# Moving the tail of image 0's convolution and its routing out of the dense experts and in between image 1's stages

### What does this kernel compute?

```python
x = x + L0_conv(ln_c(x))                       # attention
t = t + L0_ffn(ln_t(t))                        # out = tokens + sum_e combine[:, e] * expert_e(tokens)
x = x + L1_conv(ln_c(x))                       # below
t = t + L1_ffn(ln_t(t))                        # top 2 of 16: silu(x w1) * (x w2) @ w3

# L1_conv
h = einsum('bchw,oc->bohw', x, conv1_w) + conv1_b      # 128 -> 32 channels
h = group_norm(h, gn1_g, gn1_b)
y = conv3d(h, w1m);  y2 = conv2d(h, w2m, groups=32)    # the taps
z = relu(group_norm(y + y2, gnm_g, gnm_b))
z = einsum('bchw,oc->bohw', z, conv2_w) + conv2_b      # 32 -> 128 channels
z = relu(group_norm(z, gn2_g, gn2_b))
return z + res                                         # res is the block's input, ln_c(x)
```

### What was edited?

The phases inside the dense steps are spaced differently; only the first half of image 0's conv2 stays in them. The second half, its group norm, its output and `XZ`, and image 0's layer norm for the routing, its transposes and logits stand behind the dense steps, in between image 1's stages: the routing of image 0 between taps 24 and 25 of image 1, its choice behind the taps, and its slots behind image 1's middle group norm. All six groups of `XL` of image 0 are normalized on ScalarE instead of three. `RJ` becomes the end of `RS`.

```diff
--- before.py
+++ after.py
@@ -232,17 +232,16 @@
             (33, ("RX", 1)), *every(28, 4, groups("AN", "LR", 0, 1))])
         order += [("LN", "XL", 0)]
         order += beside("D", half + DLAG, DN + DLAG, [
-            (52, ("SQ", "XL", 0)), (52, ("LV", "XL", 0)), *every(53, .5, groups("LT", "XL", 0)), *every(54, .5, groups("XG", 0)),
-            *every(57, 2, groups("AN", "XL", 0)), (58, ("XC", 0)), (59, ("XCE", 0)), (59, ("GN", "XC", 0)), (61, ("GS", "XC", 0)), (63, ("GQ", "XC", 0)),
-            (65, ("XCH", 0)), *every(66, .5, taps(0, 0, 54)), (75, ("GN", "XM", 0)), (77, ("GS", "XM", 0)), (79, ("GQ", "XM", 0)), (81, ("XMH", 0)),
-            *every(82, .5, [("XU", 0, n) for n in range(8)]), (86, ("GN", "XU", 0)), (89, ("GS", "XU", 0)), (91, ("GQ", "XU", 0)),
-            *every(93, .5, groups("XUH", 0)), *every(94, .5, groups("XZ", 0)), (97, ("LN", "LR", 1, 0)), (98, ("SQ", "LR", 1, 0)),
-            (98, ("LV", "LR", 1, 0)), *every(98, .34, groups("LT", "LR", 1, 0))])
-        order += [*normed("XL", 1), *groups("RT", 1, 0), *groups("XG", 1), ("LG", 1, 0), ("RC", 1, 0, 0), ("RE", 1, 0), ("XC", 1), ("RC", 1, 0, 1),
-                  ("XCE", 1), ("RC", 1, 0, 2), ("GN", "XC", 1), ("GS", "XC", 1), ("GQ", "XC", 1), ("XCH", 1), *groups("AN", "XL", 1),
-                  *taps(1, 0, 18), *choice(1, 0, 3, 6), ("RP", 0), *taps(1, 18, 54), ("RS", 0), ("GN", "XM", 1), ("GS", "XM", 1), ("GQ", "XM", 1), ("XMH", 1),
-                  ("RJ", 0), *[("XU", 1, n) for n in range(8)], ("GN", "XU", 1), ("GS", "XU", 1), ("GQ", "XU", 1), *groups("XUH", 1), *groups("XZ", 1),
-                  *routing(1, 1), *choice(1, 1, 1, 6), ("RP", 1), ("RS", 1), ("RJ", 1),
+            (52, ("SQ", "XL", 0)), (52, ("LV", "XL", 0)), *every(53, 1, groups("LT", "XL", 0)), *every(54, 1, groups("XG", 0)),
+            *every(56, 2, groups("AN", "XL", 0)), (61, ("XC", 0)), (62, ("XCE", 0)), (62, ("GN", "XC", 0)), (65, ("GS", "XC", 0)), (67, ("GQ", "XC", 0)),
+            (69, ("XCH", 0)), *every(71, 1, taps(0, 0, 54)), (89, ("GN", "XM", 0)), (91, ("GS", "XM", 0)), (93, ("GQ", "XM", 0)), (95, ("XMH", 0)),
+            *every(96, 1, [("XU", 0, n) for n in range(4)])])
+        order += [*normed("XL", 1), *[("XU", 0, n) for n in range(4, 8)], ("GN", "XU", 0), *groups("XG", 1), ("GS", "XU", 0), ("GQ", "XU", 0),
+                  ("XC", 1), ("XCE", 1), ("GN", "XC", 1), ("GS", "XC", 1), ("GQ", "XC", 1), ("XCH", 1), *groups("XUH", 0),
+                  *taps(1, 0, 9), *groups("XZ", 0), *groups("AN", "XL", 1), *taps(1, 9, 24), *routing(1, 0), *taps(1, 24, 54),
+                  *choice(1, 0, 1, 6), ("GN", "XM", 1), ("GS", "XM", 1), ("RP", 0), ("GQ", "XM", 1), ("XMH", 1), ("RS", 0),
+                  *[("XU", 1, n) for n in range(8)], ("GN", "XU", 1), ("GS", "XU", 1), ("GQ", "XU", 1), *groups("XUH", 1), *groups("XZ", 1),
+                  *routing(1, 1), *choice(1, 1, 1, 6), ("RP", 1), ("RS", 1),
                   *[("M", b) for b in range(NB)], *[("F", b) for b in range(NB)]]
 
         group_no = {ph: k for k, ph in enumerate(ph for ph in order if ph[0] in ("LNA", "YA", "RT", "LG", "RX", "XG", "XZ"))}
@@ -261,7 +260,7 @@
         def on_act(*ph):
 
             *ln, g = ph
-            return ln[0] in ("LNA", "LR", "XL") and not (g % 2 == 0 and tuple(ln) in (("LNA", 0), ("LNA", 1), ("XL", 0), ("XL", 1), ("LR", 1, 0), ("LR", 1, 1)))
+            return ln[0] in ("LNA", "LR", "XL") and not (g % 2 == 0 and tuple(ln) in (("LNA", 0), ("LNA", 1), ("XL", 1), ("LR", 1, 0), ("LR", 1, 1)))
 
         lt_of = {k: [ph[1:] for ph in order if ph[0] == "LT" and on_act(*ph[1:]) == k] for k in (False, True)}
 
@@ -1313,8 +1312,6 @@
                         link(ins)
                 ins.then_inc(S(f"routed{b}"), 1)
 
-            def tile_experts(b):
-                E, en = EX[1], RS[:, 3, 0:EX[1]]
                 jh = J // 2
                 ej = EJ[:, 0:E * jh].rearrange("p (j e) -> p j e", e=E)
                 for hh in range(2):
@@ -1416,7 +1413,7 @@
             def group_norm(name, b):
                 {"XC": conv1, "XM": conv_mid, "XU": conv2}[name](b)
 
-            run(PRE=prepare, ST=first_stats, LN=layer_norm, LV=coefficients, LT=normalize, KE=keys, EDGE=edges, A=lambda n: attend(att, n), YA=attended, YS=attended_stats, RC=choose, RX=comb_rows, D=dense, RS=slots, RJ=tile_experts, M=moe,
+            run(PRE=prepare, ST=first_stats, LN=layer_norm, LV=coefficients, LT=normalize, KE=keys, EDGE=edges, A=lambda n: attend(att, n), YA=attended, YS=attended_stats, RC=choose, RX=comb_rows, D=dense, RS=slots, M=moe,
                 GN=group_norm, XZ=conv_sum, F=combine)
```

### Where does the old version spend its time?

The page is one execution under the profiler, slowest core; times in us unless marked ns, Lnnn a source line. Parts: engine busy times, 40 slices in busy tenths (PEclk is TensorE's granted clock), DMA queues, the critical chain, the costliest instruction groups (busy, mean ns, idle before and its releaser), DMA issues.

```text
span 718.4 us, 16000 instructions
## 1 busy us (share of the span) xinstructions
PE 555.1 (77%) x5352; PEld 462.5 (64%) x5353; DVE 356.8 (50%) x1049; ACT 354.6 (49%) x836; POOL 422.9 (59%) x484
## 2 busy tenths in 40 slices
PE   0487889779789999999998459756269999999900
PEld 0365767667468777677766347535169999999900
DVE  5867887854600523310226554362765555555523
ACT  1656778884754444631356720034136665666500
POOL 5587789755075687652344300774067777777771
PEclk9999999988989899999999658955579999999955
DMA  9342222211266364221177000112023333333536
GB/s 351 89 127 78 74 75 80 70 49 52 67 232 216 98 215 140 90 89 45 44 248 227 1 0 1 45 53 67 0 72 98 96 96 97 97 97 94 198 115 212
DMA packets 58319, 75.30 MB, mean 105 GB/s; under 512 B 9390, under 2 KB 48518, under 8 KB 57454
## 3 DMA queue, kind: packets, MB, share of 16 engines
q1 hardware_dynamic: 50894, 60.49, 26.8%
q0 software_dynamic: 5632, 11.62, 4.8%
q10 hardware_dynamic: 1728, 2.36, 0.9%
HBM read 57.96 MB, written 23.81 MB: 114 GB/s over the span
## 4 chain that ended last, share of the span: by engine, by line
PE 60%; DVE 13%; POOL 10%; issue 7%; ACT 7%; DMA 2%; SPq 0%; POOLq 0%; DVEq 0%; ACTq 0%
PE bank L798 13%; PE bank L743 9%; PE bank L760 8%; PE bank L859 8%; PE bank L809 7%; PE bank L720 3%; PE bank L318 3%; POOL gathered_or_att L568 3%; POOL padded_or_w L559 3%; DVE ln_stats L1089 2%; POOL returned L638 2%; POOL gathered_or_att L577 2%; DVE normed L1121 2%; PE bank L789 2%; PE bank L758 1%
## 5 line engine op out<-in xcount | busy, mean ns | idle before, releaser
L603 POOL TENSOR_TENSOR padded_or_w<-padded_or_w,gathered_or_att 128x384 f32<-128x384 f32 x96 | 95.4, 1000 | 95.1 <-ACT padded_or_w L977 94.8
L619 POOL DMA_INDIRECT sorted_x<-normed,slot x72 | 70.8, 983 | 89.6 <-DVE slot L1311 68.4
L638 POOL DMA_INDIRECT returned<-gathered_or_att,home_of_slot x104 | 102.7, 987 | 31.7 <-issue 23.2
L977 ACT ACTIVATE padded_or_w<-bank,moe_b 128x384 f32<-128x384 f32 x96 | 55.2, 579 | 95.8 <-PE bank L743 95.5
L760 PEld LDWEIGHTS bank<-moe_or_conv,padded_or_w 128*128 128x128 f32 x576 | 80.9, 198 | 29.9 <-issue 9.1
L760 PE MATMUL bank<-moe_or_conv,padded_or_w 128*128 128x128 f32 x576 | 83.5, 283 | 0.0
L743 PE MATMUL bank<-chan_major,moe_or_conv 128*128 128x384 f32 x192 | 82.0, 512 | 1.6 <-ACT padded_or_w L977 1.6
L991 ACT ACTIVATE att_or_moe<-bank 128x256 f32<-128x256 f32 x104 | 39.9, 383 | 60.7 <-PE bank L798 60.2
L1342 DVE TENSOR_TENSOR att_or_moe<-att_or_moe,bank 128x256 f32<-128x256 f32 x104 | 43.7, 420 | 49.5 <-PE bank L809 26.5
L798 PE MATMUL bank<-att_or_moe,chan_major 128*128 128x128 f32 x416 | 56.4, 280 | 11.0 <-DVE chan_major L1334 11.0
L658 PE MATMUL bank<-padded_or_w 64*64 64x64 f32 x1152 | 48.6, 237 | 20.6 <-issue 14.8
(11 more groups left out here) (178 smaller groups left out, 1119.2 us busy)
## 6 DMA issues: line engine op xcount, KB each, us to landing
gathered_or_att<-combine SPq DMA_DIRECT2D x24, 768.0 KB, 4.1
padded_or_w<-windows SPq DMA_DIRECT2D x192, 48.0 KB, 1.9
sorted_x<-in_pad_rows SPq DMA_DIRECT2D x26, 260.0 KB, 7.2
padded_or_w<-sorted_x SPq DMA_DIRECT2D x26, 260.0 KB
padded_or_w<-in_moe_w SPq DMA_DIRECT2D x8, 512.0 KB, 5.5
residual<-in_x_tok SPq DMA_DIRECT2D x2, 1152.0 KB, 6.3
qy<-returned SPq DMA_DIRECT2D x6, 384.0 KB, 6.8
out<-residual ACTq DMA_DIRECT2D x12, 192.0 KB, 2.1
```

What stands on the lines that cost most here:

```text
L603: nc.gpsimd.tensor_tensor(HB[n % DRING], HB[n % DRING], GB_[k % 3][:, n % 4, :], ALU.mult).then_inc(S("gated"), 1)
L619: nc.gpsimd.indirect_dma_start(xs_dram[b], bass.IndirectOffsetOnAxis(ap=POS[b][:, k, t:t + 1], axis=0), TNR[b][:, t, :], None).then_inc(S( ...
L638: nc.gpsimd.indirect_dma_start(yt_dram[b], bass.IndirectOffsetOnAxis(ap=HOMES[b][:, j:j + 1], axis=0), YR[k * RING + j % RING], None).then ...
L977: nc.scalar.activation(HB[n % DRING], banks[HBANK[n % 2]][:, 0:DG], ACT.Gelu, bias=B1C[:, e:e + 1]).then_inc(S("gelu"), 1)
```

### How fast was the old version?

| what | value |
|---|---|
| measured time | 718.16 us (717.31 to 720.21, 3 runs) |
| profiled execution: its time, its span | 720.21 us, 718.4 us |
| busy: PE, DVE, ACT, POOL | 555.1, 356.8, 354.6, 422.9 us |
| share of the chain that ended last: PE, DVE, POOL, issue, ACT | 60%, 13%, 10%, 7%, 7% |
| 360 to 375 us: PE busy | 14.34 of 15 us, granted clock 1.00 |
| 395 to 405 us: PE busy | 1.07 of 10 us, granted clock 0.61 |
| 419 to 430 us: PE busy | 2.45 of 11 us, granted clock 0.50 |
| 430 to 460 us (image 1's taps): PE busy | 29.74 of 30 us, granted clock 0.92 |
| 465 to 527 us | granted clock 0.50 to 0.53 |
| first sparse expert matmuls | 527.22 us |

### Faster or slower?

The edit cost 0.55% of the run time.

The changed kernel takes 722.69 us (median of 12 runs, 718.48 to 727.03) beside 717.88 us for the kernel before (12 runs, 713.74 to 723.41). The ratio is 1.0055, 95% interval 1.0033 to 1.0078 (an estimate from more executions than these; the quotient of the two medians is 1.0067). The ratios leave out executions over 1.5% above the fastest of their own kernel: one of the changed kernel, and three of the ten in experiment 4. The profiled execution took 722.22 us; its span is 720.4 us.

The account below looks back on a forecast made before the run. TensorE was to bound the dense steps up to 392.9 us, then a chain of short steps up to the sparse experts at 527 us. -5 - 12.5 + 12 + 3.4 gave about -2 us: 716 us, 709 to 722.

Parts of the forecast that it names:

- TensorE bounds the dense steps, they end near 388 us: Dense steps: TensorE loses half of conv2 and the conv sum's transposes, about 5 us; end near 388 us; -5 in the sum.
- Dense end to first tap in 25 us: Dense end to image 1's first tap: 25 us in place of 37.4, first tap near 413 us; -12.5 in the sum.
- 12 us back: Between image 1's taps: conv sum 6 to 7 us, routing transposes 3 and logits 4 us at full clock; +12.
- way to the slower side: Image 1's taps: TensorE waits for VectorE's layer norm, clock falls to half, some 7 us added, 723 us; slower 0.22.
- Slots and tile experts add 3.4 us: Between middle group norm and conv2 statistics: slots 7.1 us, tile experts 3.4 us on VectorE, gap 7.1 us; +3.4.
- Image 0's scatter just fits: Before the sparse experts: scatter ends about 54 us behind the middle norm, sparse experts begin 63 to 66 us behind it.
- The sparse part stays as it is: Sparse experts, at 527 us in the kernel before: the sparse part itself unchanged, no term in the sum.

Follow-up runs that it names:

- experiment 4: Against the changed kernel: two image 1 taps behind each group of image 0's conv sum, image 0's routing behind tap 33, not 24; 716.89 us, ratio 0.9959 (0.9929 to 0.9990).

### Why was the prediction wrong?

The prediction said 716 us (709 to 722), about 2 us faster; the kernel takes 722.69 us, 4 us slower by the ratio of 1.0055, and 3.0 us slower in the trace counted from the first rearranged step. The main cause of the outcome: the change does bring the first tap of image 1 forward, by 17.9 us on that count, but 15.9 us come back between the first and the last tap, where the moved work now stands and TensorE's clock falls to half behind two pieces of it, and 3.4 us more come back behind them, where slots and tile experts of image 0 hold up VectorE. Another 1.5 us come in the sparse part. With the 8 instructions of the tile experts moved to where VectorE waits for logits, and nothing else, the kernel took 718.63 us beside 719.04 us before, ratio 1.0008 (0.9982 to 1.0034), and its first sparse expert matmul came 3.2 us sooner, so that step alone is as large as the loss. With that edit, image 0's middle group norm earlier and the waits in the conv sum filled with taps, it took 716.22 us beside 720.74 us, ratio 0.9943.

In the prediction's terms: it added -5, -12.5, +12 and +3.4 to -2 us. The trace has -2.6, -15.3, +15.9 and +3.4, and +1.5 for the sparse part, together +3.0. So two terms were too hopeful by 3.9 and 2.4 us, one was too cautious by 2.8 us, and one, 1.5 us, was put at nothing.

Step by step:

- **TensorE bounds the dense steps, they end near 388 us: too hopeful by 2.4 us.** They ended at 389.3 us in an execution that was 0.96 us ahead. The gain was 2.6 us, not 5. The work did leave, but what the prediction did not cost is the clock in the last steps. The middle norm of image 0 stood too close to the end: ScalarE had to change tables twice for one root, then do two waiting GELUs (the experts' activation), and only then the norm's output, and TensorE stood for 1.55 us. Timeline of ACT, kernel after:

```profile
376.63 1.28 ACT L1020 ACT_TABLE_LOAD   x1
377.92 0.20 ACT L1020 ACTIVATE gn_values<-gn_values 128x1 f32<-128x1 f32 x1
378.14 1.28 ACT L976 ACT_TABLE_LOAD   x1
379.44 1.05 ACT L976 ACTIVATE padded_or_w<-bank,moe_b 128x384 f32<-128x384 f32 x2
380.38 1.08 ACT L1046 ACTIVATE conv_mid<-bank,gn_values 128x288 f32<-128x288 f32 x2
```

  Behind that wait the clock was 0.50 from 384 us on, and six matmuls took 1.65 us in place of 0.94. With the middle norm nine steps earlier (and the taps ahead of it closer together) the wait was gone, the clock stayed up and the dense end came 4.7 us sooner; that kernel took 720.71 us, ratio 1.0023 (0.9991 to 1.0056), for 2.9 us of the gain went to image 0's logits, which took 7.12 us there. The Trainium skill, page "ScalarE: Activation LUTs", section "What ACT_TABLE_LOAD costs", gives about 1283 ns for one load and about 1380 ns of drain with it, 2.66 us in all for a switch. The trace has 1.28 us for the load but no drain: the first load started 0.02 us behind the activation ahead of it, and the root between the two loads 0.01 us behind the first.

- **Dense end to first tap in 25 us: right in kind, 3 us too cautious.** It took 22.1 us in place of 37.4.

- **"12 us back" between the taps: the step that failed most, 15.9 us.** The parts of moved work were about as forecast: the conv sum took 5.2 us (forecast 6 to 7), the routing's transposes with their evacuations 4.0 us (3), the logits 4.2 us (4). The forecast parts add up to 13 to 14 us and entered the sum as 12. What was left out is what becomes of the taps themselves: the prediction took the clock as up and had its fall only as its way to the slower side. Image 1's taps were busy for 32.8 us in place of 29.0, and were granted 0.87 of full clock over the stretch in place of 0.92. The two lines, of the kernel before and of the kernel after, from the view of groups for the stretch of these taps:

```profile
L859 PE MATMUL bank<-moe_or_conv,toeplitz 128*128 128x288 f32 x108 | 29.0, 431 | 3.0 <-ACT moe_or_conv L1040 3.0
```

```profile
L858 PE MATMUL bank<-moe_or_conv,toeplitz 128*128 128x288 f32 x108 | 32.8, 470 | 3.0 <-ACT moe_or_conv L1039 3.0
```

  That the taps start from a low clock is not new, for the kernel before started them at 0.50 too. New are two falls behind moved work. In stretches (length, busy time and instructions of PE, PEld, DVE, ACT, POOL, granted clock, DMA share, GB/s), first two of the kernel before, then the conv sum, what follows it, the logits, and what follows them in the kernel after:

```profile
435.00:437.00 2.00, 2.00 (x10) 1.54 (x9) 0.00 (x0) 0.00 (x0) 0.00 (x0) 1.00 0.00 0
442.30:445.00 2.70, 2.70 (x12) 2.08 (x11) 2.22 (x7) 0.00 (x0) 0.00 (x0) 1.00 0.00 0
```

```profile
418.40:423.60 5.20, 2.82 (x19) 1.96 (x18) 4.44 (x16) 0.00 (x0) 0.00 (x0) 0.98 0.00 0
423.60:426.00 2.40, 2.40 (x7) 1.73 (x6) 2.33 (x10) 0.00 (x0) 0.00 (x0) 0.50 0.00 0
436.50:440.60 4.10, 4.08 (x37) 4.10 (x37) 0.00 (x0) 1.23 (x1) 0.00 (x0) 0.98 0.02 4
440.60:443.00 2.40, 2.40 (x6) 1.82 (x7) 1.63 (x4) 0.71 (x2) 0.00 (x0) 0.50 0.00 0
```

  The 90 tap matmuls (two to a tap) behind the two cuts took 25.6 us; at the pace of the kernel before behind its own cut (72 in 17.8 us) they would have taken 22.2. These 3.4 us are most of the 3.8, and the 3.8 are nearly the whole of this step's miss. (13.4 us of moved work and 3.8 us, less 1.0 us for the two prefix matmuls that stood between the taps before and now stand behind them, make 16.2 us; measured are 15.9, as the busy times of neighbours overlap a little.) With the waits for VectorE's sums filled with taps the clock was 1.00 through the sums and behind them, and the stretch, logits left out, went from 41.5 to 37.3 us. That kernel took 716.89 us (median of ten, beside 719.04 us before), but the clock fell during its logits, which took 7.0 us in place of 4.2.

- **Slots and tile experts add 3.4 us: right.** It was 3.43 us, and taking the tile experts out gave 3.2 us back at the first sparse matmul.

- **Image 0's scatter just fits: right.** It starts 18.4 us later than before, and TensorE waits 4.1 us for the rows, but the first expert matmul is still released by VectorE's weight copy.

- **The sparse part stays as it is: wrong by 1.4 us in this trace, 0.8 in a second trace of the same kernel, counted from its first expert matmul, which itself came 0.1 us later behind the conv2 statistics.** The first expert matmuls run at half clock, and the clock was lower over the first microseconds (0.78 granted from 527 to 540 us, 0.87 before); 0.85 us of the 1.41 lie between the first and the last expert matmul. No experiment was made on it, so its cause stays open.

- **The way to the slower side was named with 723 us, and that is the time, but by another path.** It had TensorE wait for the layer norm between the taps. That wait did not come: the first group was ready when tap 24 was done, and TensorE went on without a break at 432.5 us. The lowered clock did, behind the conv sum and the logits, to 3.8 us and not 7, and the rest came from the dense end and the sparse part. That the number was met is luck.

The routing's move alone, put into the kernel before, gave 719.92 us, ratio 1.0011 (0.9987 to 1.0034): the first tap came 13.6 us sooner and 13.6 us came back by the conv2 statistics, so this part alone gains nothing up to there.

What stays open: the times say 4 us (interval 2.4 to 5.6) in the first set and 1.8 us in a second set (1.0025, 0.9993 to 1.0057), and the traces 3.0 and 2.3 us. They agree within their intervals. Why image 0's logits take 4.2 to 4.9 us in four traces of kernels that move them and 6.6 to 7.1 us in three is not settled either, beyond that it is the clock.

### What carries over to other kernels?

Work that is moved from in front of a dense stretch into its middle is not free there even when every piece has the duration that was forecast: cost the dense stretch again at the clock that its new cuts leave it. When an engine's idle gap is to be filled, measure the gap and the filler: 10.5 us of VectorE work in a gap of 7.1 us is 3.4 us on the path, and a single phase of 3.4 us that had a free place elsewhere was here as large as the whole loss. And compare two traces from the first instruction that differs, for the untouched part ahead of it moved by up to 3 us from one execution to the next.

### What did the runs show of the hardware?

- A wait of TensorE of only 1.55 us, behind a stretch at full clock and busy without a break, went with a fall of the granted clock: at 382 us the six-matmul step went from 0.83 to 1.44 and then 1.65 us. With the wait taken away the clock held to the end of the dense steps (1.00 from 375 to 386 us).
- TensorE at work all the time can still run at half clock: 36 matmuls with 16 columns each took 7.86 us at granted clock 0.50 (image 1's logits) and 4.24 us at 0.98 (image 0's), with 0.50 granted right behind them. With the same order of work ahead of them, from the dense end on, image 0's took 4.24 us in one kernel and 7.12 us in one that reached them 4 us sooner; that took back 2.9 of 4.7 us. The Trainium skill, page "TensorE: Matmul & The Clock Gate", section "What's actually happening", says that the monitor behind the clock runs freely and does not start over with the kernel, so that the point of a change depends on when the work lands. The traces agree in that the same order has either duration; what the monitor saw, no run here shows.
- The granted clock of the untouched attention from 120 to 160 us was 0.87 or 0.91 in five traces and 0.83 in three, and the start of the rearranged stretch moved with it: 284.8 to 286.0 us in the five, 287.3 to 287.7 us in the three.
